# One encoding scan with restarts, a second layer's first loads ahead, and a reordered tile in a two-layer transformer kernel

### Which function is being tuned?

```python
def _cope(q, sim, pos_emb):
    G = jax.nn.sigmoid(sim)
    P = jnp.flip(jnp.cumsum(jnp.flip(G, axis=-1), axis=-1), axis=-1)
    P = jnp.minimum(P, T_MAX - 1)            # T_MAX = 64
    P_floor = jnp.floor(P)
    ...
    E = jnp.einsum('bnc,ct->bnt', q, pos_emb)
    w = P - P_floor
    return w * E_ceil + (1.0 - w) * E_floor

sim = jnp.einsum('bid,bjd->bij', q, k) * scale
sim = sim + _cope(q, sim, pos_emb)
attn = jax.nn.softmax(sim, axis=-1)
out = jnp.einsum('bij,bjd->bid', attn, v)
...
return out @ Wout + b_out
```

### What does the change do?

In the attention, `passed` is held with the query tile outermost, `[P, UT, WB]`, and one scan over 1,024 elements replaces the four of 256. Its multiplier `kept` is 1, and 0 at the start of each query tile, where the first addend holds the start value. GpSimd adds that start value in one more small operation for each unit, and writes `kept` once. `cope` is held by blocks of 256 keys. The value rows of a head have a semaphore of their own, and VectorE's first scan no longer waits for all of GpSimd's tables.

At unit 60 of 64 SyncE loads most of layer 1's first rows and its output weights into the buffers of head slots 0 and 1. In layer 1 the residual rows have their own semaphore, the second tile's rows are loaded ahead of the experts' weights, VectorE adds the biases earlier and divides both lanes' probabilities after both shifts, and TensorE projects both lanes of the next tile before it turns the probabilities; in the last tile it does the second last tile's narrow products there.

```diff
@@ -1430,6 +1430,7 @@
 SLOTS = 4
+LATE_HEADS = 2
 HEADS = 32
@@ -1456,11 +1457,13 @@
         v = ahead["v"] + [sb(f"v{slot}", [P, TILES, DH])[:] for slot in range(1, SLOTS)]
-        heads = {"q": q, "k": k, "v": v, "slot_loaded": ahead["slot_loaded"]}
+        value_loaded = ahead["value_loaded"]
+        heads = {"q": q, "k": k, "v": v, "slot_loaded": ahead["slot_loaded"], "value_loaded": value_loaded}
         pos, fold, slot_loaded = ahead["pos"], ahead["fold"], ahead["slot_loaded"]
...
         cap = sb("cap", [P, 1])
-        ones, caps = spread(one[:], P, WB), spread(cap[:], P, WB)
+        kept = sb("kept", [P, UT * WB], BF16)
+        caps = spread(cap[:], P, WB)
@@ -1477,13 +1480,14 @@
         routed = sb("routed", [P, 2, WB, UT])
-        passed = sb("passed", [P, WB, UT])
+        passed_rows = sb("passed", [P, UT, WB])
+        passed = passed_rows[:].rearrange("p t j -> p j t")
         carry = sb("carry", [P, UT])
...
         last_base = sb("last_base", [P, UT])
-        cope = sb("cope", [P, UT, S])
+        cope = sb("cope", [P, S // WB, UT, WB])
         slants = sb("slants", [P, 2, WB, UT])
@@ -1495,7 +1499,7 @@
             nc, ctx, "at",
-            "dve odd first first_odd coped gate_sim tanhs gate tanhs_ahead gate_ahead scanned low counted flag floors16 lifted laid picked slants encoded filled "
+            "dve odd first first_odd first_step coped gate_sim tanhs gate tanhs_ahead gate_ahead scanned low counted flag floors16 lifted laid picked slants encoded filled "
             "table table_out sim logits exp inverted turned turned_out av av_out folded folded_out out "
@@ -1503,10 +1507,10 @@
         units = [(n // per_head % SLOTS, n % per_head) for n in range(count)]
-        READY = 2 + LEVELS - 1
+        READY = 4 + LEVELS - 1
         turns = HEADS // SLOTS
-        LOADED = 7 * 16
+        LOADED = 6 * 16
@@ -1578,9 +1582,22 @@
         def _(sp):
+            def load_ahead():
+                for done in (stored_even, stored_odd):
+                    sp.wait_ge(done, (HEADS - LATE_HEADS) * per_head // 2 * 16)
+                for lane, heads_of_lane in ((0, H), (1, H - LATE_HEADS)):
+                    sp.dma_start(ahead["w_b"][:, lane, 0:heads_of_lane * DH].rearrange("p (h d) -> p h d", d=DH),
+                                 scratch["o"][lane * H:lane * H + heads_of_lane, 0:P, :].rearrange(
+                                     "h t d -> t h d")).then_inc(ahead["rows_ahead"], 16)
+                sp.dma_start(ahead["w_c"][:].rearrange("p k (m n) -> p (k m) n", n=D),
+                             a["L1_attn_Wout"].rearrange("(k p) n -> p k n", p=P)).then_inc(ahead["w_out_loaded"], 16)
             for slot in range(1, SLOTS):
...
             for n in range(count):
+                if n == (HEADS - LATE_HEADS) * per_head:
+                    load_ahead()
                 sp.wait_ge(sig["out"], n + 1)
@@ -1593,6 +1610,7 @@
                 sp.wait_ge(slot_loaded[slot], LOADED * turns)
+                sp.wait_ge(value_loaded[slot], 16 * turns)
             end_of_pass(sp, "sync", 0, meet)
@@ -1605,6 +1623,9 @@
             nc.gpsimd.memset(cap[:], CAP).then_inc(ready, 1)
+            starts = kept[:].rearrange("p (t j) -> p t j", t=UT)
+            nc.gpsimd.memset(starts[:, :, 0:1], 0.0).then_inc(ready, 1)
+            nc.gpsimd.memset(starts[:, :, 1:WB], 1.0).then_inc(ready, 1)
             for level in reversed(range(1, LEVELS)):
@@ -1621,13 +1642,16 @@
                 pool.wait_ge(sig["first_odd"], m + 1)
-                nc.gpsimd.tensor_tensor(passed[:, 0, :], first_odd[:], slopes[:, m % 2, 0, :], ALU.mult).then_inc(
+                nc.gpsimd.tensor_tensor(first_odd[:], first_odd[:], slopes[:, m % 2, 0, :], ALU.mult).then_inc(
+                    sig["first_step"], 1)
+                pool.wait_ge(sig["first_step"], m + 1)
+                nc.gpsimd.tensor_tensor(passed[:, 0, :], first_odd[:], slopes[:, m % 2, KNOTS - 1, :], ALU.add).then_inc(
                     sig["first"], 1)
...
                     pool.wait_ge(sig["logits"], UT * m)
-                nc.gpsimd.memset(cope[:, :, WB:S], 0.0).then_inc(sig["filled"], 1)
+                nc.gpsimd.memset(cope[:, 1:S // WB], 0.0).then_inc(sig["filled"], 1)
             pool.wait_ge(ready, READY)
@@ -1740,6 +1764,8 @@
                 pe.wait_ge(sig["turned_out"], done + 1)
+                if t == 0 and u == 0:
+                    pe.wait_ge(value_loaded[slot], (n // per_head // SLOTS + 1) * 16)
                 if t == 0 and n:
@@ -2039,10 +2065,9 @@
                 dve.wait_ge(sig["first"], m + 1)
-                for t in range(UT):
-                    nc.vector.tensor_tensor_scan(
-                        cope[:, t, 0:WB], ones, passed[:, :, t], slopes[:, m % 2, KNOTS - 1, t:t + 1],
-                        ALU.mult, ALU.add).then_inc(sig["coped"], 1)
+                nc.vector.tensor_tensor_scan(
+                    cope[:, 0].rearrange("p t j -> p (t j)"), kept[:], passed_rows[:].rearrange("p t j -> p (t j)"),
+                    0.0, ALU.mult, ALU.add).then_inc(sig["coped"], UT)
@@ -2091,7 +2116,7 @@
                 more.tick(nc.vector.tensor_copy(last_slope[:], last_routed[:, behind - 1, :]))
-                more.tick(nc.vector.tensor_copy(last_base[:], cope[:, :, WB - 1] if blk == 1
+                more.tick(nc.vector.tensor_copy(last_base[:], cope[:, 0, :, WB - 1] if blk == 1
                                                 else base[:, :, behind - 1]))
@@ -2167,7 +2192,7 @@
                 more.sync()
-                more(nc.vector.tensor_tensor(cope[:, :, first:first + width], base[:, :, every],
+                more(nc.vector.tensor_tensor(cope[:, first // WB, :, first % WB:first % WB + width], base[:, :, every],
                                              frac[:, every, :].rearrange("p j t -> p t j"), ALU.add))
@@ -2179,7 +2204,8 @@
                 nc.vector.tensor_tensor_reduce(
-                    logits[:, done % 2, :], bank[:, 2:4, :].rearrange("p n c -> p (n c)"), cope[:, t, :],
+                    logits[:, done % 2, :].rearrange("p (n j) -> p n j", j=WB),
+                    bank[:, 2:4, :].rearrange("p n (c j) -> p (n c) j", j=WB), cope[:, :, t, :],
                     -1.0, 3.0e38, ALU.add, ALU.min, minus_top[:, n % 2, t:t + 1]).then_inc(sig["logits"], 1)
@@ -2191,8 +2217,9 @@
-            dve.wait_ge(ready, READY)
+            dve.wait_ge(ready, 4)
             scan(0)
+            dve.wait_ge(ready, 4 + 2)
             lifted4 = lift(0, 4)
@@ -2222,6 +2249,7 @@
             encode(0, passed_all)
+            dve.wait_ge(ready, READY)
             extra(0)
@@ -2275,7 +2303,7 @@
-def build_layer1(nc, a, keep, scratch, result):
+def build_layer1(nc, a, keep, scratch, result, ahead):
     with ExitStack() as ctx:
@@ -2283,20 +2311,19 @@
-        wq_loaded, wo_loaded, w_out_loaded = sem("wq_loaded"), sem("wo_loaded"), sem("w_out_loaded")
+        wq_loaded, wo_loaded, x_loaded = sem("wq_loaded"), sem("wo_loaded"), sem("x_loaded")
         small_loaded, rows_loaded, stored = sem("small_loaded"), sem("rows_loaded"), sem("stored")
...
         wo = sb("wo", [P, PAIRS, D])
-        w_out = sb("w_out", [P, PAIRS, D])
+        o_in, w_out = ahead["w_b"], ahead["w_c"][:].rearrange("p k (m n) -> p (k m) n", n=D)
         b_out = sb("b_out", [P, D])
...
         SMALL_LOADS = 3 * 16
-        ROW_LOADS = (B + 1) * 16
         EXPERT_LOADS = 4 * 16
@@ -2306,7 +2333,6 @@
         x_in = sb("x_in", [P, B, D])
-        o_in = sb("o_in", [P, B, INNER])
         o_t = sb("o_t", [P, B, PAIRS, P])
@@ -2345,17 +2371,19 @@
         def _(sp):
+            def load_x(c):
+                if c:
+                    sp.wait_ge(sig["x_att"], B * c)
+                sp.dma_start(x_in[:], scratch["x"][:, c * P:(c + 1) * P, :].rearrange("b p d -> p b d")).then_inc(
+                    x_loaded, 16)
             def load_rows(c):
-                if c:
-                    sp.wait_ge(sig["o_turned"], B * c)
+                sp.wait_ge(sig["o_turned"], B * c)
                 for lane in range(B):
...
                                      "h t d -> t h d")).then_inc(rows_loaded, 16)
-                if c:
-                    sp.wait_ge(sig["x_att"], B * c)
-                sp.dma_start(x_in[:], scratch["x"][:, c * P:(c + 1) * P, :].rearrange("b p d -> p b d")).then_inc(
-                    rows_loaded, 16)
+                load_x(c)
@@ -2367,16 +2395,18 @@
-            load_rows(0)
-            sp.dma_start(w_out[:], a["L1_attn_Wout"].rearrange("(k p) n -> p k n", p=P)).then_inc(w_out_loaded, 16)
+            sp.dma_start(o_in[:, 1, (H - LATE_HEADS) * DH:].rearrange("p (h d) -> p h d", d=DH),
+                         scratch["o"][HEADS - LATE_HEADS:HEADS, 0:P, :].rearrange("h t d -> t h d")).then_inc(
+                             rows_loaded, 16)
+            load_x(0)
             sp.dma_start(wq_t[:], a["L1_w_q_t"].rearrange("(k p) n -> p k n", p=P)).then_inc(wq_loaded, 16)
...
```

(39 more changed lines are left out.)

### Where does the old version spend its time?

One profiled execution on the slowest core, in us unless ns is written; L12 is line 12 of the kernel. 1 busy time (PEld: TensorE's weight loads), 2 busy tenths in 40 slices (PEclk: granted clock), 3 DMA queues, 4 the chain that ended last, 5 costly groups with the idle time before them and its releaser, 6 DMA issues. The chain is left out here.

```text
span 2720.2 us, 45282 instructions
## 1 busy us (share of the span) xinstructions
PE 2318.3 (85%) x17138; PEld 1592.6 (59%) x17138; DVE 2175.0 (80%) x3559; ACT 1853.6 (68%) x3220; POOL 380.5 (14%) x398
## 2 busy tenths in 40 slices
PE   5899999995488788778888888888878868799998
PEld 4677777773255455445555555555545545567676
DVE  4666666664799999999999999999999997246453
ACT  1455555542699799779999999999979967212121
POOL 0000000000322122112222212222212211000000
PEclk9999999997699999889999999999999989899999
DMA  4022222222512112111212122121211100622421
GB/s 151 5 67 70 71 70 71 70 65 73 89 31 49 34 31 54 30 29 31 54 31 54 31 43 43 29 54 32 54 29 31 31 5 8 178 55 56 111 56 44
DMA packets 282744, 144.28 MB, mean 53 GB/s; under 512 B 189569, under 2 KB 274690, under 8 KB 282114
## 3 DMA queue, kind: packets, MB, share of 16 engines
q1 hardware_dynamic: 282370, 139.76, 21.8%
HBM read 93.59 MB, written 46.14 MB: 51 GB/s over the span
## 5 line engine op out<-in xcount | busy, mean ns | idle before, releaser
L1642 PE MATMUL banks_at<-at_k,at_q 128*128 128x512 bf16 (+2 forms) x1536 | 281.5, 316 | 95.6 <-DVE at_minus_top L2181 85.6
L1884 ACT COPY at_routed<-at_routed 128x1024 f32<-128x1024 f32 x320 | 335.1, 1047 | 31.3 <-DVE at_routed L2008 27.0
L2008 DVE COPY_PREDICATED at_routed<-at_lifted,at_routed 128x1024 f32<-128x1024 int16 x256 | 338.2, 1321 | 1.7 <-ACT at_routed L1884 1.7
L2181 DVE CUSTOM_DVE_ANT_0 at_logits<-banks_at,at_cope 128x1024 f32<-128x1024 f32 x256 | 310.2, 1212 | 9.0 <-PE banks_at L1642 8.7
L1723 PE MATMUL banks_at<-at_slants,keep_ident 128*128 128x256 f32 x512 | 277.7, 632 | 43.7 <-DVE at_slants L2036 43.7
L1891 ACT ACTIVATE at_logits<-at_logits,at_minus_top 128x1024 f32<-128x1024 f32 x256 | 293.9, 1148 | 6.7 <-DVE at_minus_top L2181 1.7
L1734 PE MATMUL banks_at<-keep_ident,at_logits 128*128 128x128 f32 x2048 | 276.4, 278 | 8.2 <-ACT at_logits L1891 1.3
L1734 PEld LDWEIGHTS banks_at<-keep_ident,at_logits 128*128 128x128 f32 x2048 | 219.5, 141 | 82.6 <-ACT at_logits L1891 69.1
L1898 ACT COPY at_probs_t<-banks_at 128x1024 f32<-128x1024 f32 x256 | 256.4, 1002 | 8.6 <-PE banks_at L1734 8.0
L1871 ACT ACTIVATE at_lifted<-at_floors 128x128 int16<-128x128 int16 (+2 forms) x896 | 260.7, 374 | 0.0
L1642 PEld LDWEIGHTS banks_at<-at_k,at_q 128*128 128x128 bf16 x1536 | 123.0, 101 | 203.2 <-DVE at_minus_top L2181 103.3
(11 more groups left out here) (332 smaller groups left out, 4418.0 us busy)
## 6 DMA issues: line engine op xcount, KB each, us to landing
scratch_q<-l_q SPq DMA_DIRECT2D x16, 768.0 KB, 5.3
scratch_k<-l_k SPq DMA_DIRECT2D x16, 768.0 KB, 4.7
l_w<-in_L_ffn_w SPq DMA_DIRECT2D x16, 704.0 KB, 6.0
at_k<-scratch_k SPq DMA_DIRECT2D x24, 384.0 KB, 5.2
scratch_v<-l_probs_t SPq DMA_DIRECT2D x16, 512.0 KB, 6.0
scratch_o<-at_out SPq DMA_DIRECT2D x64, 128.0 KB, 2.0
l_o_in<-scratch_o SPq DMA_DIRECT2D x16, 512.0 KB, 9.2
at_k<-scratch_k SPq DMA_DIRECT2D x24, 256.0 KB, 6.0
```

Source lines behind the costliest of these rows:

```text
L1642: last = nc.tensor.matmul(out, q[slot][:, tile, query_part, :], keys(key_part), start=(step == 0), stop=(step == len(PRODUCTS) - 1))
L1884: nc.scalar.copy(out, lower).then_inc(sig["laid"], 1)
L2008: nc.vector.copy_predicated(out, mask_of(m, level), upper).then_inc(sig["picked"], 1)
L2181: nc.vector.tensor_tensor_reduce(logits[:, done % 2, :], bank[:, 2:4, :].rearrange("p n c -> p (n c)"), cope[:, t, :], -1.0, 3.0e38, ALU.a ...
```

### What were the times without the change?

| | |
|---|---|
| time, median of 3 runs | 2726.96 us (2726.5 to 2730.96) |
| the profiled execution | 2721.96 us, span 2720.2 us |
| TensorE (PE) busy | 2318.3 us, 85% |
| VectorE (DVE) busy | 2175.0 us, 80% |
| ScalarE (ACT) busy | 1853.6 us, 68% |
| GpSimd (POOL) busy | 380.5 us, 14% |
| mean granted TensorE clock | 0.962 of full speed |

### What did the forecast say?

VectorE was taken to set the pace through the attention, each unit's saving or cost counting 64 times. Sum: 2727 - 4 - 28 - 25 + 45 = 2715 us, 2670 without the write penalty; predicted 2712, between 2668 and 2725.

### Did it help?

Change in run time: +0.87%.

The kernel after the change took 2753.45 us (median of 4 runs, 2749.49 to 2754.83), the kernel before 2728.96 us (median of 4 runs). The ratio is 1.0087, with a 95% interval of 1.0069 to 1.0104: 0.9% slower. Measured again on another chip it was 2753.71 against 2732.04 us, ratio 1.0078 (1.0057 to 1.0098).

What follows compares the result with a forecast made beforehand.

Steps and rivals of the forecast that it cites:

- The single scan: Attention's encoding: one scan of 1,024 elements, 2.3 us, replaces four filling about 2.65; 0.4 us less per unit, 25 us in all.
- The strided write: Attention's product feeding the scan, written 1 KB apart: 0.7 us more per unit, 45 us in all, likelihood two in three.
- The attention's start: VectorE's first scan no longer waits until 696.11 for GpSimd's tables: 4 us less.
- Layer 1: TensorE's idle time ahead of two turnings shrinks: about 15 us (attended rows) and about 13 (probabilities), 28 in the sum.
- The way named as the strongest to the other side: Attention's product: a 1 KB jump pays twice the 16-byte step's price, 90 us in all, giving about 2760 us; slower 0.10.

### Why was the prediction wrong?

The change made the kernel 0.9% slower, 2753.45 against 2728.96 us. The main cause is the product of steps and slopes, whose result is now written with neighbouring elements 1 KB apart: it takes 2,018 ns instead of 1,221 ns, once in each of 64 units of an attention in which VectorE sets the pace, 51 us in all. With that write put back in a row and the single scan run over it in that order (so its sums cross query tiles and the output is not the reference's), and all else of the change kept, the kernel took 2700.35 us, 1.3% under the kernel before on the same chip. The single scan, which should have paid for half of this, gave nothing.

The prediction was 2712 us, between 2668 and 2725, with a chance of 0.80 that the kernel would be faster. Its terms:

- The strided write was priced at 0.7 us per unit, 45 us, from ScalarE's strided write in the same trace. It was 0.80 us, 51 us. The mechanism was right and the size 6 us too small. The Trainium skill's "Advanced Engine Details and Errata" (SBUF Cachelines) names a penalty for accesses that fall in a different 16-byte line each time; the trace agrees, with 0.78 ns more per element over 1,020 elements.
- The single scan was to give back 0.4 us per unit, 25 us. This is the step that failed. The scan itself was as forecast (2,279 ns), but the next VectorE instruction began 2.70 us after the scan's start, where it had begun 2.66 us after the first of four. Behind the scan stands a conditional, whose control instructions VectorE's sequencer runs itself. In 45 of 58 units without extra keys the first semaphore count came 2.8 us behind its branch, and the branch starts ahead of the scan (0.66 us before, 0.50 us with the change); with the five counts behind it, the next instruction began 2.83 us after the single scan's start and 2.68 us after the first of four, about when the four ended. In the 13 other units, where the chain was short, the next instruction did begin 0.4 us sooner (2.22 against 2.61 us). With the strided write taken out, one scan (2700.35 us) was no faster than four (2697.34 us). Reading the conditional's flag ahead of the scan gave 15.7 us back (2738.02 against 2753.71 us), which shows that the conditional held the saving. The prediction read busy times and overlaps of the four scans, and left out that a second chain ended beside them. In the kernel before, the masking began 0.11 us behind the last count in 36 of 58 units, just as it does where the chain ends last, and in one unit that was looked at 0.16 us of idle time ended by "issue" stood there.
- The attention's start was to give 4 us. The first scan did begin 4.2 us sooner after TensorE's first scores (5.0 instead of 9.2 us), but the first slants only 0.8 us sooner (31.1 instead of 32.0 us). Part of it was lost at once: ScalarE makes the floors behind its second table reading, so VectorE waited 2.52 us for them instead of 1.12 us. Where the rest went was not followed.
- Layer 1 was to give 28 us. It gave 27.8 us, from the last unit's slants to the end. TensorE's idle time fell by 17.2 us ahead of the turning of the attended rows (15 forecast) and by 12.5 us ahead of that of the probabilities (13 forecast). With the old encoding put back, so with this part and the split waits alone, the kernel took 2697.34 us, ratio 0.9867.
- Six units that encode extra keys grew by 13.9 us together, of which the prediction said nothing. Their longer products account for about 6 us (0.80 us for the long one and 0.17 for the short one in each). In three of them VectorE also waited 2.3 us for TensorE's scores, 7 us together, and in three it stood idle for 1.9 us ("issue") behind the conditional that asks for still more keys, against one such unit in the kernel before. What delayed the scores was not tested.

In the profiled executions the span grew by 32.4 us where the sum had it shrink by 12. Of these 44 us the scan makes 25, the size of the write 6, what is left of the units with extra keys 8, the start 3, and an earlier stretch that the change does not touch 2. Between the medians the growth is 24.5 us, since the profiled execution of before (2721.96 us) was a short one. The way named as the strongest to the other side, a write of twice the price, was not what happened: the write cost what it was likely to cost, and the gain that should have paid for half of it never came.

### What carries over to other kernels?

When instructions on the pacing engine are merged, look at what the engine's sequencer does behind them. Here a branch was followed by 2.8 us without an instruction, four queued scans covered that almost exactly, and a single shorter one uncovered it. The sequencer's rows (DVEq) of the trace before show such a chain: compare the time from the branch to the next engine instruction with the work queued ahead of it before counting a saving. A small idle time ended by "issue" is a sign of it. And a layout that suits one instruction is paid by the one that writes it: price the write over all its elements, by a strided row of the same trace, before counting what the reader gains.

### What did the runs show of the hardware?

- VectorE's product of 1,020 elements in fp32 took 1,222 ns when written in a row and 2,018 ns with neighbouring elements 1 KB apart, with the same inputs. At 252 elements, in the blocks of extra keys, it took 421 and 591 ns.
- A scan cost about 2.1 ns per further element in the four forms seen, which took 334 ns (64 elements, start value read from memory), 673 ns (256, constant start), 732 ns (256, start from memory) and 2,279 ns (1,024, constant start). A strided read or write of 16 bytes per element, which the 256-element forms had, did not add to that rate.
- Behind the conditional's branch VectorE's sequencer began its next instruction 2.8 us later (2.7 to 3.1) in 45 of the 58 units that were compared, and 0.52 us later in 12 of the other 13 (1.6 in one). Nothing is on record in between. The five semaphore counts then took 0.37 us and the engine's next instruction began 0.11 us behind the last. The kernel before has the same 45 and 13. What fills the 2.8 us, and what is different in the 13, was not tested.
